# Smaller last dense rounds, an earlier start of counting and preloaded places in a three-layer graph network

**Profiler page.** The page is one execution under the profiler, slowest core; times in us unless marked ns, Lnnn a source line. Parts: engine busy times, 40 slices in busy tenths (PEclk is TensorE's granted clock), DMA queues, the critical chain, the costliest instruction groups (busy, mean ns, idle before and its releaser), DMA issues.

```text
span 2995.3 us, 45976 instructions
## 1 busy us (share of the span) xinstructions
PE 2389.7 (80%) x14658; PEld 1410.2 (47%) x14658; DVE 1134.4 (38%) x3903; ACT 689.0 (23%) x1244; POOL 1648.3 (55%) x1687
## 2 busy tenths in 40 slices
PE   1478888887799888899997477877887878788777
PEld 1124444433344444344444355655555656655556
DVE  8556666675211113223223233323333333333333
ACT  5465566663300002101001211111111111111111
POOL 5765665661566662665560665555555555555553
PEclk9999999998899999999998658888878878878888
DMA  4367777784677775677884333333332332333331
GB/s 122 117 222 246 252 253 250 252 265 152 210 225 239 228 229 162 201 230 213 241 241 135 116 93 82 89 87 82 85 84 83 86 86 83 90 84 85 84 93 43
DMA packets 332203, 465.70 MB, mean 155 GB/s; under 512 B 35716, under 2 KB 281639, under 8 KB 325303
## 3 DMA queue, kind: packets, MB, share of 16 engines
q1 hardware_dynamic: 260776, 268.84, 30.3%
q0 software_dynamic: 63984, 131.14, 15.4%
q10 hardware_dynamic: 7200, 62.72, 5.5%
HBM read 378.93 MB, written 83.64 MB: 154 GB/s over the span
## 4 chain that ended last, share of the span: by engine, by line
PE 59%; issue 13%; another core or an unknown queue 10%; ACT 7%; DVE 7%; ACTq 2%; DVEq 1%; POOL 0%; DMA 0%; POOLq 0%
PE bank L1005 23%; PE bank L1052 14%; PE bank L1029 6%; ACT shared L814 6%; PE bank L962 6%; PE bank L981 2%; PE bank L965 2%; ACTq L814 1%; DVE region L1470 1%; PE bank L984 1%; PE bank L1146 1%; PE bank L1067 1%; PE bank L1202 0%; DVEq L1426 0%
## 5 line engine op out<-in xcount | busy, mean ns | idle before, releaser
L746 POOL DMA_INDIRECT gath<-table,src_sb x1593 | 1551.2, 974 | 1152.2 <-issue 499.4
L1005 PE MATMUL bank<-region,parts 128*128 128x500 f16 x4116 | 993.8, 379 | 51.4 <-issue 36.5
L1430 DVE TENSOR_TENSOR acc<-acc,bank 128x31 f32 (+1 forms) x548 | 105.2, 192 | 1382.3 <-remote 902.8
L1005 PEld LDWEIGHTS bank<-region,parts 128*128 128x128 bf16 x4116 | 364.3, 98 | 458.1 <-issue 92.4
L1052 PE MATMUL bank<-shared,parts 128*128 128x384 bf16 x1890 | 421.7, 371 | 101.8 <-issue 91.6
L814 ACT CAST shared<-bank 128x490 f32 x600 | 373.2, 622 | 264.0 <-ACT shared L814 113.6
L962 PE MATMUL bank<-onehot,region 128*128 128x31 f32 x1662 | 253.2, 289 | 110.4 <-ACT region L908 58.1
L962 PEld LDWEIGHTS bank<-onehot,region 128*128 128x128 f32 x1662 | 266.5, 225 | 144.1 <-issue 72.1
L1052 PEld LDWEIGHTS bank<-shared,parts 128*128 128x128 bf16 x1890 | 205.1, 109 | 272.0 <-issue 184.0
L908 ACT ACTIVATE region<-region 128x384 f32<-128x384 f32 x260 | 134.4, 522 | 793.0 <-DVE region L1547 625.3
L981 PE MATMUL bank<-region 128*128 128x490 bf16 x600 | 238.9, 406 | 88.0 <-ACT shared L814 51.1
(11 more groups left out here) (166 smaller groups left out, 1412.0 us busy)
## 6 DMA issues: line engine op xcount, KB each, us to landing
region<-counts SPq DMA_DIRECT2D x252, 625.0 KB
counts<-shared ACTq DMA_DIRECT2D x50, 1225.0 KB
region<-in_edge_T SPq DMA_DIRECT2D x138, 384.0 KB
gath<-table,src_sb POOLq DMA_INDIRECT x1593
region<-counts SPq DMA_DIRECT2D x28, 500.0 KB
table<-parts SPq DMA_DIRECT2D x36, 384.0 KB, 2.6
shared<-in_src_row SPq DMA_DIRECT2D x17, 192.0 KB
acc<-in_x SPq DMA_DIRECT2D x12, 256.0 KB, 5.3
```

The lines of the kernel that those rows point to most:

```text
L746: pool.indirect_dma_start(out=(gath if l == 3 else gath_parts)[:, BT * place + j, :], out_offset=None, in_=table[l], in_offset=bass.Indire ...
L1005: mm = nc.tensor.matmul(sum_bank(ordinal).rearrange("p (b n) -> p b n", b=RG), parts[:, hi, a, :], ring[:, q, :, h * G:(h + 1) * G], start ...
```

**Starting point.**

| quantity | value |
| --- | --- |
| median of 3 runs | 2993.91 us (2986.74 to 3000.21) |
| profiled execution, its own time | 2997.07 us |
| its span | 2995.3 us |
| PE / PEld busy | 2389.7 / 1410.2 us |
| DVE / ACT / POOL busy | 1134.4 / 689.0 / 1648.3 us |
| 600 casts of count banks (ACT) | 373.2 us |
| 4116 dense matmuls in layers 0 to 2 (PE) | 993.8 us |

**Reference program.**

```python
h = relu(layernorm(x))
def sage(x, W_l, b_l, W_r):
    agg = segment_sum(x[src], dst, N) / maximum(deg, 1)[:, None]
    return agg @ W_l.T + b_l + x @ W_r.T
h1 = relu(sage(h, ...1)); h2 = relu(sage(h1, ...2)) + h1
x = x + sage(h2, ...3)
h = relu(layernorm(x))
messages = silu(concat([h[src], edge_attr]) @ mw1 + mb1)
agg = segment_sum(messages, dst, N)
out = x + h + silu(concat([h, agg]) @ uw1 + ub1) @ uw2 + ub2
```

**Change tried.** The layer normalisation is spread over ticks that begin at -54: nine chunks start before the first counting tick, and four start in ticks 0, 6, 12 and 18. Only the 33 preparation steps up to the key come before counting; 12 steps, the sum of left-over edges and the first one-hot sets of blocks come in ticks 0 to 52. Only the first chunk of x is loaded before the edge lists. In layer 0 gather blocks begin at tick 78, nine in 40 ticks, and dense steps at tick 80. Layer 1 uses 49 groups densely and layer 2 47, so their tenth round has four and two groups (400 and 200 columns), and layers 1 and 2 have 81 and 89 gather blocks in place of 77 each. The places of the last round's groups are read ahead of its drain. Between layers ScalarE no longer copies the turned rows to SBUF; VectorE subtracts from the bank itself, and the bank is freed later, when that has been done.

The core of the diff (a changed order of scratch tiles is only shown in its start):

```diff
 assert len(DEGREE_AT) * DB == GT and len(ADD_AT) == RG and ADD_AT[-1] < DEGREE_AT[0] and PAD_DST >= NP + W
-ROUNDS = [R0, NR, NR, 0]
+GROUPS = [R0 * RG, NG - 1, NG - 3, 0]
+SPLITS = sorted({g * GT for g in GROUPS[:3] if g < NG})
+ROUNDS = [-(-g // RG) for g in GROUPS]
 ROUNDS_BEFORE = [sum(ROUNDS[:l]) for l in range(4)]
-FIRST = [r * RG * GT // BT for r in ROUNDS]
+FIRST = [g * GT // BT for g in GROUPS]
 BLOCKS = [NB - f for f in FIRST]
 BLOCKS_BEFORE = [sum(BLOCKS[:l]) for l in range(5)]
 STEPS = [r * NTILE for r in ROUNDS]
-LEAD, STEP_NUM, STEP_DEN = 96, 3, 4
-BLOCK_FROM, BLOCK_NUM, BLOCK_DEN, BLOCK_TAIL = 13, 5, 1, 4
+LEAD, STEP_NUM, STEP_DEN = 80, 3, 4
+BLOCK_FROM, BLOCK_NUM, BLOCK_DEN, BLOCK_TAIL = 78, 40, 9, 4
+
+
+def groups_in(l, r):
+
+    return min(RG, GROUPS[l] - RG * r)
 def steps_done(l, i):
...
         yield i, range(n0, n), range(steps_done(l, i - 1) if i else 0, steps_done(l, i))
+AHEAD_CHUNKS, CHUNK_TICKS = 9, 6
+DEVIATION_AT, SCALE_AT, POSITIVE_AT, PART_AT, ROWS_TURN_AT, SECOND_AT, FEATURES_AT = 1, 3, 4, 6, 7, 9, 10
+LN_FROM = -AHEAD_CHUNKS * CHUNK_TICKS
+PREPARED_AT, COUNT_LEFT_AT, TAKE_LEFT_AT, FIRST_HOTS_AT, FLAG_AT = 30, 32, 40, 42, 52
+
+
+def normalising(i, lag):
+
+    return [c for c in range(NCH) if (c - AHEAD_CHUNKS) * CHUNK_TICKS + lag == i]
+
+
 EARLY = 3
 LAPS = 7
 DIRECT = 2
...
-        wides = [KS, NT, NT, NC, NC, NC + 2, NC, NC, NC, NC, NT, NT]
-        iota_i, dst_i, first_i, src_high, src_low, start_i, own_i, carry_i, offset_i, valid_i, outside_i, real_i = (
+        assert 4 * NC + 3 * NT <= PIECES // 2
+        wides = [NC, NC, NC, NC, NT, NT, NT, KS, NT, NC, NC, NC + 2]
+        own_i, carry_i, offset_i, valid_i, dst_i, outside_i, real_i, iota_i, first_i, src_high, src_low, start_i = (
             scratch[:, sum(wides[:n]):sum(wides[:n + 1])] for n in range(len(wides)))
         start_f, own, carry, offset, valid, outside, real = (
             a.bitcast(F32) for a in (start_i, own_i, carry_i, offset_i, valid_i, outside_i, real_i))
...
                 n = JC if c < NCH - 1 else JL
                 sp.dma_start(kept(c, n), node_rows(x, c, n)).then_inc(x_chunk_in[chunk_sem(c)], 16)
-            for c in range(EARLY):
-                load_x_chunk(c)
+            load_x_chunk(0)
             sp.dma_start(dst_i, dst_t).then_inc(edges_in, 16)
             sp.dma_start(first_i, tile_first.to_broadcast([P, NT])).then_inc(edges_in, 16)
             sp.dma_start(first_row[:, :], dst_first).then_inc(edges_in, 16)
             sp.dma_start(src_sb[:, :], src_t).then_inc(edges_in, 16)
-            for c in range(EARLY, NCH):
+            for c in range(1, NCH):
                 load_x_chunk(c)
             for to, of in [(wl[:, :, :], WlT), (wr[:, :, :], WrT), (mw[:, :, :], mw1.rearrange("(t k) m -> k t m", t=2)),
                            (uw[:, :, :], uw1.rearrange("(t k) m -> k t m", t=2)), (uw2_sb[:, :], uw2),
...
-                sp.dma_start(ring[:, q, :, 0:w * G],
-                             counts[bass.ds(RG * r, RG), :, at * G:(at + w) * G].rearrange("b p n -> p b n")
+                g = groups_in(l, r)
+                sp.dma_start(ring[:, q, 0:g, 0:w * G],
+                             counts[bass.ds(RG * r, g), :, at * G:(at + w) * G].rearrange("b p n -> p b n")
                              ).then_inc(counts_in[q], 16)
             def load_edges(h):
...
-            staggered((0, deviation(st[0])), (1, positive), (2, first_part), (3, second_part(st[0], rest_rows)),
-                      (4, features(st[0], "turned", 2)))
+            def normalise_chunks(i):
+                for c in normalising(i, DEVIATION_AT):
+                    deviation(st[0])(c, c % 2, JC if c < NCH - 1 else JL)
+                for c in normalising(i, POSITIVE_AT):
+                    positive(c, c % 2, JC if c < NCH - 1 else JL)
+                for c in normalising(i, PART_AT):
+                    first_part(c, c % 2, JC if c < NCH - 1 else JL)
+                for c in normalising(i, SECOND_AT):
+                    second_part(st[0], rest_rows)(c, c % 2, JC if c < NCH - 1 else JL)
+                for c in normalising(i, FEATURES_AT):
+                    features(st[0], "turned", 0)(c, c % 2, JC if c < NCH - 1 else JL)
+
+            for i in range(LN_FROM, 0):
+                normalise_chunks(i)
             act.wait_ge(consts_in, 16 * 11)
             for l in range(4):
...
                         act.wait_ge(tile_counted, t + 1)
                         after(act, counts_ready, t)
                         nc.scalar.copy(stage[:, g % 2, :, bass.ds(at, CW)], count_bank(t)).then_inc(counts_ready, 1)
+                        normalise_chunks(t)
                         if t % GT == GT - 1:
                             act.wait_ge(counts_ready, t + 1)
...
                     def by_rows(c, q, n):
                         act.wait_ge(s["turned"], c + 1)
-                        after(act, s["rest_ready"], c - 1)
-                        nc.scalar.copy(rows[:, q, 0:n], by_tile(2 + q, n)).then_inc(s["rows_ready"], 1)
                         nc.scalar.copy(parts[:, c * JC:c * JC + n, 0, :], by_tile(2 + q, n)).then_inc(s["part0_ready"], 1)
                     staggered((4, second_part(s, hn)), (2, by_rows), (0, convolved))
...
                     m.then_inc(s[turned], 1)
                 return stage
-            staggered((0, turn_rows(st[0], kept_rows, "turned", 2)))
-            pe.wait_ge(st[0]["hT_ready"], NCH)
-            pe.wait_ge(prep, PREP_LEFT)
-            nc.tensor.matmul(bank[7][:, 0:1], ones, left_n[:, :], start=True, stop=True).then_inc(left_sum, 1)
+            def turn_chunks(i):
+                for c in normalising(i, ROWS_TURN_AT):
+                    turn_rows(st[0], kept_rows, "turned", 0)(c, c % 2, JC if c < NCH - 1 else JL)
+
+            for i in range(LN_FROM, 0):
+                turn_chunks(i)
             pe.wait_ge(consts_in, 16 * 11)
-            pe.wait_ge(flag_ready, 1)
             def sum_block(l, n):
...
                 if hi % JC == 0 and r == 0:
                     pe.wait_ge(st[l]["parts_ready"], hi // JC + 1)
+                g = groups_in(l, r)
                 for a in range(3):
-                    mm = nc.tensor.matmul(sum_bank(ordinal).rearrange("p (b n) -> p b n", b=RG), parts[:, hi, a, :],
-                                          ring[:, q, :, h * G:(h + 1) * G],
+                    mm = nc.tensor.matmul(sum_bank(ordinal)[:, 0:g * G].rearrange("p (b n) -> p b n", b=g), parts[:, hi, a, :],
+                                          ring[:, q, 0:g, h * G:(h + 1) * G],
                                           start=(hi == 0 and a == 0), stop=(hi == NTILE - 1 and a == 2))
...
                 for i, blocks, steps in ticks(l):
                     if l == 0 and i < NC:
                         count_tile(i)
+                        turn_chunks(i)
+                    if l == 0 and i == COUNT_LEFT_AT:
+                        pe.wait_ge(prep, PREP_LEFT)
+                        nc.tensor.matmul(bank[7][:, 0:1], ones, left_n[:, :], start=True, stop=True).then_inc(left_sum, 1)
+                    if l == 0 and i == FLAG_AT:
+                        pe.wait_ge(flag_ready, 1)
+                        n_left = pe.value_load(left_flag[0:1, 0:1], min_val=0, max_val=EP)
                     for n in blocks:
+                        if l == 0 and n == 0:
+                            pe.wait_ge(st[0]["hT_ready"], NCH)
                         sum_block(l, n)
                     for d in steps:
                         dense_step(l, d)
...
-                    after(pe, s["part0_ready"], c - 1)
+                    after(pe, s["rest_ready"], c - 1)
...
                 step(nc.vector.tensor_scalar(outside, rel_f, 0.0, None, ALU.is_lt))
-                step(nc.vector.tensor_scalar(real, dst_i, float(N), None, ALU.is_lt))
                 yield
...
                 step(nc.vector.tensor_tensor(offset, dst_c, start_f[:, 0:NC], ALU.subtract))
                 step(nc.vector.tensor_tensor(own, dst_c, start_f[:, 1:NC + 1], ALU.is_lt))
-                step(nc.vector.memset(own[:, SPLIT - 1:SPLIT], 1.0))
+                for t in SPLITS:
+                    whole = nc.vector.memset(own[:, t - 1:t], 1.0)
+                step(whole)
                 yield
                 step(nc.vector.scalar_tensor_tensor(out=own, in0=offset, scalar=float(CW), in1=own, op0=ALU.is_lt, op1=ALU.mult))
                 step(nc.vector.tensor_tensor(carry, dst_c, start_f[:, 1:NC + 1], ALU.is_equal))
                 step(nc.vector.tensor_tensor(valid, dst_c, start_f[:, 2:NC + 2], ALU.is_lt))
                 yield
                 step(nc.vector.tensor_tensor(carry, carry, valid, ALU.mult))
-                step(nc.vector.memset(carry[:, SPLIT - 1:SPLIT], 0.0))
+                for t in SPLITS:
+                    cut = nc.vector.memset(carry[:, t - 1:t], 0.0)
+                step(cut)
```

(104 more changed lines are left out.)

**Effect.** The edit cost 2.0% of the run time.

The changed kernel took 3054.08 us (median of 10 runs, 3041.11 to 3070.6), the kernel before 2993.76 us (10 runs): ratio 1.0196, 95% interval 1.0163 to 1.0229. The change lost some 60 us where 45 were forecast to be won.

A forecast was written before the change was run, and what follows sets the result against it. Bound: VectorE's order of work ahead of counting, ScalarE and TensorE near their limit in counting. Terms 23 - 13 + 6 + 5 + 4 + 9 + 11 + 3 = 48 us, some lost to DMA waits: 2949 us, range 2928 to 2974.

The forecast's parts named there:

- What bounds the kernel: VectorE's order of work ahead of counting; ScalarE and TensorE both near their limit in counting.
- The price of a block: Layers 1 and 2: 4 and 12 more gather blocks at 0.40 us each cost 2 and 5 us.
- saved on columns: Layers 1 and 2: last-round steps with fewer columns save 6 and 19 us, if time follows columns.
- The forecast of 4 and 9 us won: Net gain in layers 1 and 2 after added blocks, with 5 us off for layer 2's short last round.
- Cheaper short steps: Layers 1 and 2: steps losing 100 and 300 of 500 columns get cheaper from 0.66 us, if time follows columns.
- An earlier start of counting: Ahead of counting: the first cast of a count bank moves from 93 to 70 us, 23 us earlier.
- The moved chunks: Counting in layer 0: four normalisation chunks and moved VectorE steps add some 13 us.
- early ticks without blocks: Counting in layer 0: gather blocks missing from the early ticks give back perhaps 6 us.
- What denser ticks take back: Layer 0: 12 fewer dense steps behind the last tick give 8 us, of which denser ticks take back 3.
- Places read ahead: Adds of groups: less waiting saves about 4 us in layers 0 and 1 and 3 in layer 2.
- Rows split from the bank: Between layers: VectorE working from the bank, without ScalarE's copy, gives about 3 us.
- The way to the other side: Moved chunks delay tables and gathers, stalling counting ticks and short rounds: 3010 us; slower by over 0.5% had chance 0.02.

**Why the prediction was wrong.**

The main cause: in layers 0 to 2 the time goes with the number of gathers that GpSimd issues, before the change as after it, and the change asks for them closer together in layer 0 and adds 48 of them in layers 1 and 2. With one gather in three left out and all other work kept, the changed kernel fell from 3054 to 2805 us, and counting ran at 107 instead of 87 casts in 100 us. With a third of the bytes in as many gathers it still took 3046 us. So it is their number that costs. The paces of one gather, before and after, were 1.70 and 1.72 us in counting, 1.52 and 1.52 in layer 1, 1.59 and 1.56 in layer 2: nearly the same in both kernels, in each stage. In counting a block of three gathers took about 5.1 us whether 5, 4.8 or 4.44 ticks lay in it, so the casts fell from 99 to 93 and 87 in 100 us.

Yet TensorE did not wait for the gathered rows. In the pages of both kernels, before and after, its idle time ahead of the blocks' matmuls (the last figures) is nearly all "issue" and not a DMA:

```profile
L965 PE MATMUL bank<-onehot,gath 128*128 128x31 bf16 x2439 | 112.1, 179 | 27.4 <-issue 27.2
```

```profile
L998 PE MATMUL bank<-onehot,gath 128*128 128x31 bf16 x2583 | 120.3, 179 | 35.2 <-issue 34.9
```

By the packets of the gathers' queue, a gather landed 3.3 to 3.5 us after its issue (medians of the layers), and in both kernels the rows of every block lay ready at least 6.7 us, in the middle case over 20 us, before the block's sum began. With six places in place of seven they lay ready 5 to 6 us less, and the kernel took no longer. What the traces show instead is stops that GpSimd and TensorE share. This is one of them in layer 1 of the kernel before:

```profile
908.29 0.95 POOL L746 DMA_INDIRECT gath<-table,src_sb  x1 [0.30 <-issue]
...
909.70 0.37 PE L1005 MATMUL bank<-region,parts 128*128 128x500 f16 x1 [0.34 <-issue]
...
911.10 0.58 PE L1005 MATMUL bank<-region,parts 128*128 128x500 f16 x2 [1.02 <-issue]
...
911.99 0.94 POOL L746 DMA_INDIRECT gath<-table,src_sb  x1 [2.76 <-PE bank L965]
```

The sum that freed the place for the last of these gathers had ended 6.1 us before it, so GpSimd was not waiting for that, whatever the row says. In layer 1 the gathers mostly came nine in a row, 1.25 us apart, followed by such a stop: 25 stops of over 1 us among 231 gathers before, 28 among 243 after, 2.6 to 2.7 us each in the mean. Nine times 1.25 us and the rest of the stop make the pace of 1.52. Between 810 and 1130 us of the kernel before, these stops took 64 us, a fifth of the time, and 26 of TensorE's 36 idle us lay in them. With one gather in three left out GpSimd came to rest before nearly every block, and TensorE was idle for 3 of 280 us. What sets a stop off is not shown. Of the 39 us lost in layer 2's dense span, 35 were idle time of TensorE (26.6 us before, 61.5 after). Of the 13 lost in layer 1 only 3 were, and 10 were longer busy time at a mean granted clock of 0.94 in place of 0.98.

The Trainium skill, in GPSIMD Engine Reference, When to use GPSIMD, says that for a DMA that a kernel issues through GpSimd, a pair of that engine's cores generates the descriptors; this fits a cost that goes with the number of gathers and not with their bytes, though no run here measured the descriptors by themselves.

Point by point:

- **What bounds the kernel.** The prediction took ScalarE and TensorE as near their limit in counting, and TensorE's columns as the measure in layers 1 and 2. This step failed: with a third fewer gathers the same casts came at 107 in 100 us and layer 1's dense span fell from 397 to 329 us. The profile of before had the sign: GpSimd was busy 60 us of 100, and each gather had 0.30 us behind its 0.95, so 59 gathers in 100 us left some 26 us. Between 300 and 600 us, 46.8 us went in 27 stops for which the profile shows no engine of the kernel.
- **The price of a block** was put at TensorE's 0.40 us. This is the term that was mis-sized. A block is three gathers, at 1.52 to 1.56 us each: 4.6 to 4.7 us. What the layers lost says the same: 13 us and the estimated 6 saved on columns are 19 us for 4 blocks in layer 1, and 39 and 19 are 58 us for 12 in layer 2, 4.8 us a block. Layer 1's 12 and layer 2's 36 added gathers stretched their streams from 348.5 to 368.4 and from 365.2 to 414.6 us. The forecast of 4 and 9 us won (the second after 5 us taken off for the short round) became 13 and 39 us lost in the dense spans. With the last rounds full again the change's loss went from 2.0% to 0.6%; the smaller rounds alone, put into the kernel before, cost 1.3%.
- **Cheaper short steps.** A step of 400 columns took 0.53 us, as priced. Nothing came of it, since the added blocks cost more.
- **An earlier start of counting** was forecast at 23 us; the first cast came 15 us sooner in the profiled run, and 20 in the traces of other kernels with the same start. With the closer blocks nothing was left of it: the last cast came 43 us later. That is not for the later tables. The closer schedule alone, put into the kernel before, had its first gather on time and its last cast at 753.9 us, 35 us late. With blocks again five ticks apart, and from tick 53, the changed kernel had its first gather 31 us late, and its last cast came 11 us sooner than before and the end of layer 0's dense steps 7 us sooner. Against the kernel before with the smaller rounds alone these were 7 and 3 us. So of 20 us at most 7 reached the end of layer 0.
- **The moved chunks** were put at 13 us, with 6 given back by early ticks without blocks. With blocks again five ticks apart, counting took 634.6 us against 625.5, 9 us longer, near the 7 forecast; no run has the chunks alone.
- **What denser ticks take back** was put at 3 us. At the 1.04 us a tick of the kernel before, blocks 4.44 ticks apart leave 4.6 us for three gathers, and these took 5.1: ticks became 1.14 us. This step failed. The schedule alone, in the kernel before, cost 1.1%, and undoing most of it in the changed kernel gained as much.
- **Places read ahead** were forecast at 4 us in layers 0 and 1 each. In layer 0 the five adds ran from 728.49 to 734.5 us before and from 763.44 to 766.5 after, 3 us less; in layer 1 the first add to the next stage's start went from 6.0 to 2.0 us, with four adds in place of five, and to 2.8 us with five. So reading ahead gave 3 us in each. This step held in kind, at 3 us for 4. In layer 2 it was not isolated.
- **Rows split from the bank** were forecast at 3 us. The stretch between layers 1 and 2 shrank by 7 us, 4 of them by the adds; the rest fits, but no run isolated it.
- **The way to the other side** named late tables that stall the gathers, with 3010 us. Its sign was right and its mechanism was not: the tables were late, but the loss in layer 0 is there with tables on time, and in the short rounds it came from the added gathers. It was too small by 44 us.

What stays open is what sets off the stops, and so what makes a gather take 1.5 to 1.7 us where its record and turnaround make 1.25. It is neither its bytes nor the seven places: with six the kernel took 3043 us. TensorE stands in many of them and not in all: it was idle for a quarter of the time of GpSimd's stops of over 1 us between 300 and 600 us of the changed kernel (20.5 of 77.9 us), and for 18% of the whole stretch, so in counting the tie is weaker than in layer 1.

**What to carry to other kernels.**

Before trading dense work for gathered work, ask what one more gather costs the whole kernel, with its stops, and not what its matmuls cost: here 0.40 us of sums on TensorE came with 4.6 to 5.1 us of the stage. Check in the windows whether one engine's count per 100 us stays the same while the others' change: an engine 60% busy can be the one whose work sets the time. An equal pace does not say that anybody waits for it; for that, compare when its results are ready with when they are used. A run that leaves out a third of the suspect while keeping all that depends on it tells at once what it costs. And an earlier start of one stream is worth only what the others let through: here at most 7 of 20 us.

**What the runs showed of the hardware.**

With the gathers close together, TensorE at times got its instructions one by one, about 0.7 us apart. The timeline of the changed kernel in layer 1, where no wait stands between these matmuls of a step:

```profile
1114.98 0.37 PE L1039 MATMUL bank<-region,parts 128*128 128x500 f16 x1 [1.12 <-issue]
1114.99 0.10 PEld L1039 LDWEIGHTS bank<-region,parts 128*128 128x128 bf16 x1 [0.62 <-issue]
1115.70 0.37 PE L1039 MATMUL bank<-region,parts 128*128 128x500 f16 x1 [0.35 <-issue]
1116.40 0.10 PEld L1039 LDWEIGHTS bank<-region,parts 128*128 128x128 bf16 x1 [1.32 <-issue]
1117.12 0.37 PE L1039 MATMUL bank<-region,parts 128*128 128x500 f16 x1 [1.04 <-issue]
```

Such spells were in the kernel before too. With two of three gathers TensorE was busy in all 220 us from 780 to 1000 us, in layer 1, so there they were gone. That they come from late instruction fetches is a guess. The Trainium skill, in Runtime: NRT & Kernel Launch, Instruction fetch mechanics, says that each sequencer fetches its instructions over a DMA queue in blocks of 16 KiB; the trace agrees on the size, with 123 packets and 2.02 MB on one instruction queue, 16.4 KB each, but it doesn't tie a spell to a packet. Without a third of the gathers as many such packets came in layer 1 (15 in 280 us, against 15 in 340) and hardly a spell, so a fetch alone doesn't make one.

TensorE's clock followed its stops. In one stop in counting, the windows of 1 us of the changed kernel show TensorE standing from 585 us (first figures: busy time and count of TensorE; third from the end: granted clock):

```profile
587.00:588.00 1.00, 0.00 (x0) 0.00 (x0) 0.54 (x1) 0.00 (x0) 0.00 (x0) 1.00 0.32 78
588.00:589.00 1.00, 0.00 (x0) 0.00 (x0) 0.58 (x2) 0.37 (x1) 0.00 (x0) 0.67 0.06 20
589.00:590.00 1.00, 0.54 (x3) 0.32 (x4) 1.00 (x3) 0.37 (x2) 0.52 (x1) 0.50 0.26 18
...
594.00:595.00 1.00, 1.00 (x4) 0.32 (x3) 0.89 (x2) 0.65 (x2) 0.00 (x0) 0.50 1.02 431
595.00:596.00 1.00, 1.00 (x17) 0.65 (x16) 0.71 (x3) 0.58 (x1) 0.00 (x0) 0.92 0.94 350
```

```profile
584.08 0.80 PE L1039 MATMUL bank<-region,parts 128*128 128x500 f16 x3
...
589.89 1.47 PE L1039 MATMUL bank<-region,parts 128*128 128x500 f16 x3
```

At 0.50, the 1.2 GHz level, three dense matmuls took 1.47 us against 0.80 at 1.00, 2.4 GHz. Between 300 and 700 us the mean granted clock was 0.92 against 0.99 before, so a stop that ended at the lower clock, like this one, was paid for a second time after it ended.
